# Graph attention and graph convolution: turning rows earlier in the slot, gathering four chunks ahead, and making half of the place one-hots on ScalarE

## What was changed

TensorE turns the rows of chunk g+2 right behind the edge products, ahead of the first pair's count. GpSimd gathers and splits four chunks ahead rather than three, two gathers on each side of its first subtraction, and its second subtraction comes first for chunk g+3. ScalarE's order in a slot is changed to match. Of pairs in buffer k = 1, ScalarE makes the place one-hots, a slot ahead, as relu(1 - |lo - iota|): four Abs activations into a buffer `away` and one Relu over all four. VectorE makes them only for k = 0, and does its one-hot of destinations (L1282) ahead of the marks.

```diff
+        one_col = sb("one_col", [128, 1])
+        away = bufP[0:P, 4900:5400].rearrange("p (t j c) -> p t j c", t=2, j=JA)
# GpSimd
-            def gather_x(q, g):
-                pool.wait_ge(s_idx_x, g + 1)
-                pool.sem_inc(s_pad, 1)
-                for j in range(G):
+            def gather_x(q, g, js):
+                if js[0] == 0:
+                    pool.wait_ge(s_idx_x, g + 1)
+                    pool.sem_inc(s_pad, 1)
+                for j in js:
...
             def slot(q, g):
-                if within(g + 2):
-                    part3(q, g + 2)
-                if within(g + 3):
-                    gather_x(1 - q, g + 3)
-                    rest1(1 - q, g + 3)
...
+                if not (isinstance(g, int) and g == -2):
+                    part3(1 - q, g + 3)
+                gather_x(q, g + 4, (0, 1))
+                rest1(q, g + 4)
+                gather_x(q, g + 4, (2, 3))
# ScalarE
-            def slot(i, q, pairs):
+            def places(m, k, seen):
+                act.wait_ge(s_counted, m + 1)
+                for t in range(2):
+                    for j in range(JA):
+                        off = act.activation(away[:, t, j, :], iota_p[0:P, :], ACT.Abs, bias=loA[:, bass.ds(2 * m + t, 1), j], scale=-1.0)
+                off.then_inc(s_away, 1)
+                act.wait_ge(s_away, seen + 1)
+                act.activation(ohl[:, k, :, :, :].rearrange("p t j c -> p (t j c)"), away.rearrange("p t j c -> p (t j c)"), ACT.Relu,
+                               bias=one_col[0:P, 0:1], scale=-1.0).then_inc(s_placed, 1)
+
+            def slot(i, q, pairs, ahead):
                 g = 2 * i + q
-                if within(g + 2):
-                    part2(q, g + 2)
-                if within(g + 3):
-                    index_x(i + 1 + q, 1 - q, g + 3)
-                    part1(i + 1 + q, 1 - q, g + 3)
                 if within(g + 1):
                     relu(g + 1, 1 - q)
                 for m, k, seen in pairs:
                     narrow(m, k, seen)
+                if within(g + 3):
+                    part2(1 - q, g + 3)
                 rads(g, q)
                 if within(g + 2):
                     copies(g + 2, q)
+                if within(g + 4):
+                    index_x(i + 2, q, g + 4)
                 for m, k, seen in pairs:
                     if k == 1:
                         puts(m, k)
+                if within(g + 4):
+                    part1(i + 2, q, g + 4)
+                for m, k, seen in ahead:
+                    if k == 1:
+                        places(m, k, seen)
# TensorE
-            def count(m, k):
+            def count(m, k, seen):
                 pe.wait_ge(s_marked, m + 1)
+                if k == 1:
+                    pe.wait_ge(s_placed, seen + 1)
                 pe.wait_ge(s_taken, m + 2)
...
                 edges(q, g)
-                m, k, seen = pairs[0]
-                count(m, k)
                 if within(g + 2):
                     turn(i + 1, q, g + 2, isinstance(g, int) and g == 0)
+                m, k, seen = pairs[0]
+                count(m, k, seen)
# VectorE
+            dve.memset(one_col[:, :], 1.0)
...
-                        dve.tensor_scalar(ohl[:, k, t, j, :], iota_p[0:P, :], loA[:, bass.ds(2 * m + t, 1), j], None, ALU.is_equal)
+                        if k == 0:
+                            dve.tensor_scalar(ohl[:, k, t, j, :], iota_p[0:P, :], loA[:, bass.ds(2 * m + t, 1), j], None, ALU.is_equal)
                         oh_pair = dve.tensor_scalar(ohp[:, k, t, j, :], iota_pair[0:P, :], pairA[:, bass.ds(2 * m + t, 1), j], None, ALU.is_equal)
...
+                one_hot(i, q, g)
                 for m, k, seen in pairs:
                     mark(m, k)
-                one_hot(i, q, g)
```

More of the change, by code:

```diff
@@ L255, in gnn @@
         s_gated, s_values, s_k, s_qk, s_alpha = (sem(n) for n in ("s_gated", "s_values", "s_k", "s_qk", "s_alpha"))
-        s_cnt0, s_marked, s_counted, s_taken, s_narrowed, s_dropped = (sem(n) for n in ("s_cnt0", "s_marked", "s_counted", "s_taken", "s_narrowed", "s_dropped"))
+        s_cnt0, s_away, s_placed, s_marked, s_counted, s_taken, s_narrowed, s_dropped = (sem(n) for n in ("s_cnt0", "s_away", "s_placed", "s_marked", "s_counted", "s_taken", "s_narrowed", "s_dropped"))
         s_adj_st, s_adj_res_st = ([sem(f"{n}{k}") for k in range(2)] for n in ("s_adj_st", "s_adj_res_st"))
@@ L577, in slot @@
             def slot(q, g):
-                if within(g + 2):
-                    part3(q, g + 2)
-                if within(g + 3):
-                    gather_x(1 - q, g + 3)
-                    rest1(1 - q, g + 3)
-            gather_x(0, 0)
-            gather_x(1, 1)
+                if not (isinstance(g, int) and g == -2):
[3 more added lines that the diff above has]
+                gather_x(q, g + 4, (2, 3))
+            for q in range(2):
+                gather_x(q, q, range(G))
             for q in range(2):
@@ L588, in _ @@
                 part3(q, q)
-            gather_x(0, 2)
-            rest1(0, 2)
+            for q in range(2):
+                slot(q, q - 2)
             with pool.Fori(0, IT - 2) as i:
@@ L593, in _ @@
                     slot(q, 2 * i + q)
-            for g in range(NC - 4, NC - 2):
-                slot(g % 2, g)
+            part3(1, NC - 1)
             pool.sem_inc(s_weighted, NV)
@@ L729, in _ @@
             copies(1, 1)
-            slot(0, 0, [])
-            slot(0, 1, two_pairs(0))
-            with act.Fori(1, TWO // 2) as i:
-                for q in range(2):
-                    slot(i, q, two_pairs(2 * i + q - 1))
-            slot(TWO // 2, 0, two_pairs(TWO - 1))
-            slot(TWO // 2, 1, one_pair(TWO // 2, 0))
+            index_x(1, 1, 3)
+            part1(1, 1, 3)
+            part2(0, 2)
+            act.wait_ge(s_qst, 16)
+            places(*two_pairs(0)[1])
+            slot(0, 0, [], two_pairs(1))
+            slot(0, 1, two_pairs(0), two_pairs(2))
+            with act.Fori(1, TWO // 2 - 1) as i:
+                for q in range(2):
+                    slot(i, q, two_pairs(2 * i + q - 1), two_pairs(2 * i + q + 1))
+            slot(TWO // 2 - 1, 0, two_pairs(TWO - 3), two_pairs(TWO - 1))
+            slot(TWO // 2 - 1, 1, two_pairs(TWO - 2), [])
+            slot(TWO // 2, 0, two_pairs(TWO - 1), one_pair(TWO // 2, 1))
+            slot(TWO // 2, 1, one_pair(TWO // 2, 0), [])
             with act.Fori(TWO // 2 + 1, IT - 2) as i:
-                slot(i, 0, one_pair(i - 1, 1))
-                slot(i, 1, one_pair(i, 0))
+                slot(i, 0, one_pair(i - 1, 1), one_pair(i, 1))
+                slot(i, 1, one_pair(i, 0), [])
             for i in (IT - 2, IT - 1):
-                slot(i, 0, one_pair(i - 1, 1))
-                slot(i, 1, one_pair(i, 0))
+                slot(i, 0, one_pair(i - 1, 1), one_pair(i, 1))
+                slot(i, 1, one_pair(i, 0), [])
             for m, k, seen in one_pair(IT - 1, 1):
```

## The program it belongs to

```
# attention, for each edge e = (src, dst)
k = (x[src] * (edge_sh @ Wang_k.T)) @ Wlin_k * (relu(edge_attr @ W1k + b1k) @ W2k)
v = (x[src] * (edge_sh @ Wang_v.T)) @ Wlin_v * (relu(edge_attr @ W1v + b1v) @ W2v)
alpha = per head: q[dst] . Wdot . k
out = segment_softmax(alpha, dst) * v, summed by dst, @ Wout
x = layernorm(x + out)
# convolution, 3 layers on y = x
agg = segment_sum(y[src], dst);  y = batchnorm(relu(relu((y + agg) @ W1 + b1) @ W2 + b2))
out = layernorm(x + y)
```

## Baseline

| | us |
|---|---|
| time, median of 3 runs (lowest, highest) | 2800.46 (2798.89, 2801.24) |
| the profiled execution's own time / its span | 2800.83 / 2799.0 |
| TensorE (PE) busy | 2127.9 (76%) |
| VectorE (DVE) busy | 2075.5 (74%) |
| ScalarE (ACT) busy | 1029.4 (37%) |
| GpSimd (POOL) busy | 1446.3 (52%) |

### Profiler output for the unedited kernel

The page is one execution under the profiler, slowest core; times in us unless marked ns, Lnnn a source line. Parts: engine busy times, 40 slices in busy tenths (PEclk is TensorE's granted clock), DMA queues, the critical chain, the costliest instruction groups (busy, mean ns, idle before and its releaser), DMA issues.

```text
span 2799.0 us, 73957 instructions
## 1 busy us (share of the span) xinstructions
PE 2127.9 (76%) x15819; PEld 1721.5 (62%) x15819; DVE 2075.5 (74%) x6422; ACT 1029.4 (37%) x2105; POOL 1446.3 (52%) x1458
## 2 busy tenths in 40 slices
PE   3277777778777777777777777785369997989895
PEld 2167766667766676666766766774257776444443
DVE  4679999999999999999999877774777777020204
ACT  1045555555555555555555555550010001010101
POOL 4356666666666666666666777760048884000000
PEclk8579999999999999999999999995579998999997
DMA  3444444444444444444444444444347775334241
GB/s 66 56 108 117 117 113 115 117 117 115 112 117 117 116 117 113 115 117 117 117 114 115 120 116 116 110 113 92 42 142 224 225 224 169 138 150 174 115 184 36
DMA packets 395383, 344.07 MB, mean 123 GB/s; under 512 B 284796, under 2 KB 325184, under 8 KB 392639
## 3 DMA queue, kind: packets, MB, share of 16 engines
q1 hardware_dynamic: 252175, 233.47, 28.7%
q0 software_dynamic: 69056, 54.09, 8.7%
q10 hardware_dynamic: 74096, 55.77, 7.0%
HBM read 236.91 MB, written 105.21 MB: 122 GB/s over the span
## 4 chain that ended last, share of the span: by engine, by line
PE 41%; DVE 24%; issue 15%; DVEq 10%; ACT 5%; DMA 2%; POOL 1%; SPq 0%; ACTq 0%; POOLq 0%
PE bank L1046 12%; PE bank L929 7%; PE bank L938 7%; DVE bufR L1312 5%; ACT bufR L645 4%; PE bank L901 3%; DVE bufR L1311 3%; PE bank L898 3%; DVEq L1481 3%; DVE qk L1290 3%; DVEq L1311 2%; PE bank L919 2%; DVE bufP L1478 2%; DVEq L1312 1%; PE bank L921 1%
## 5 line engine op out<-in xcount | busy, mean ns | idle before, releaser
L564 POOL DMA_INDIRECT xg<-in_x_dram,idx_slot x800 | 977.1, 1221 | 292.7 <-issue 287.1
L1312 DVE TENSOR_SCALAR bufR<-iota_pair,mark_mem 125x250 bf16<-125x250 f16 x1424 | 482.2, 342 | 0.0
L1311 DVE TENSOR_SCALAR bufR<-iota_p,mark_mem 125x125 bf16<-125x125 bf16 x1424 | 471.5, 333 | 0.0
L919 PE MATMUL bank<-W2c,bufA 128*125 128x192 f32 x1600 | 414.8, 343 | 1.5 <-DVE bufP L1275 1.5
L929 PE MATMUL bank<-bufR 125*125 125x250 bf16 x1424 | 235.6, 289 | 234.0 <-DVE bufR L1312 234.0
L921 PE MATMUL bank<-Wlv,bufA 128*125 128x128 f32 x1600 | 363.6, 310 | 0.0
L938 PE MATMUL bank<-bufP,bufR 125*125 125x64 bf16 x2688 | 223.7, 238 | 176.1 <-ACT bufR L645 139.7
L606 POOL TENSOR_TENSOR bufA<-bufR,alpha_em 125x544 f32<-125x544 f32 x224 | 247.6, 1111 | 209.8 <-issue 181.0
L938 PEld LDWEIGHTS bank<-bufP,bufR 125*125 125x125 bf16 x2688 | 198.7, 155 | 224.6 <-issue 103.3
L929 PEld LDWEIGHTS bank<-bufR 125*125 125x125 bf16 x1424 | 154.8, 142 | 266.6 <-issue 264.8
L920 PEld LDWEIGHTS bank<-Wlk,bufA 128*125 128x125 f32 x1600 | 297.6, 198 | 0.0
(11 more groups left out here) (229 smaller groups left out, 3735.4 us busy)
## 6 DMA issues: line engine op xcount, KB each, us to landing
v_table<-bufP SPq DMA_DIRECT2D x200, 272.0 KB, 2.2
bufR<-v_table SPq DMA_DIRECT2D x112, 272.0 KB, 3.0
bufR<-v_table ACTq DMA_DIRECT2D x112, 272.0 KB, 3.1
alpha_em<-adj SPq DMA_DIRECT2D x9, 3125.0 KB, 11.0
bufA<-adj SPq DMA_DIRECT2D x9, 3125.0 KB, 9.8
bufR<-local_dst SPq DMA_DIRECT2D x224, 125.0 KB, 3.1
adj<-bufR SPq DMA_DIRECT2D x358, 62.5 KB
adj<-bufR ACTq DMA_DIRECT2D x356, 62.5 KB
```

What stands on the lines that cost most here:

```text
L564: pool.indirect_dma_start(xg[:, q * G + j, :], None, x, bass.IndirectOffsetOnAxis(ap=idx_slot[:, q, j:j + 1], axis=0)).then_inc(s_x_rows[q ...
L919: pe.matmul(pair_bank(j // 2)[:, j % 2, 0:DK + D], lhsT=hidT[:, q, e], rhs=W2c[:, :], start=True, stop=True)
L1311: dve.tensor_scalar(ohl[:, k, t, j, :], iota_p[0:P, :], loA[:, bass.ds(2 * m + t, 1), j], None, ALU.is_equal)
L1312: oh_pair = dve.tensor_scalar(ohp[:, k, t, j, :], iota_pair[0:P, :], pairA[:, bass.ds(2 * m + t, 1), j], None, ALU.is_equal)
```

## Expected

VectorE was taken to bound the two-pair stage; slots fall to 8.0 us, 0.9 us less in each of 156, 140 us, plus 9 us from one-pair slots, less some microseconds at the edges: 2655 us, 80% between 2590 and 2760 us.

## Timing with the edit

Run time went down by 2.9%.

The changed kernel takes 2722.07 us (median; 2713.78 to 2725.38) against 2799.68 us for the kernel before: ratio 0.9707, 95% interval 0.9686 to 0.9728. It is faster by 78 us; the forecast was 145 us.

What follows compares the result with a forecast made beforehand.

Steps and rivals of the forecast that it cites:

- VectorE sets the length of a two-pair slot, before and after: Two-pair stage: VectorE sets the pace, busy 743.70 of 800 us; afterwards three engines stand near 7.4 us a slot.
- VectorE's 8.26 us of work a slot becomes about 7.4 us: Two-pair slot: VectorE's work falls from 8.26 to about 7.4 us as four of eight place one-hots leave it.
- the forecast's 0.9 us: Two-pair slot: estimated saving on VectorE from moving four one-hots, at most 4 x 0.335 = 1.34 us, less for overlapping neighbours.
- The forecast's 7.3 us a slot for GpSimd's work and gaps: GpSimd, two-pair slot: gathers and their gaps 6.4 us plus about 0.9 us of subtractions, 7.3 us in all.
- ScalarE would need 7.4 to 8.3 us a slot: ScalarE, two-pair slot: 4.8 us work, 1.3 us before L657, and five new operations, together 7.4 to 8.3 us.
- The price of the five new operations: ScalarE, each slot: five added operations cost between 1.3 and 2.2 us, judged by L657 and L645.
- the 1.3 us of waiting ahead of a cast: ScalarE, two-pair slot: 1.3 us before L657, counted on top of 4.8 us of work.
- the strongest way to a slower kernel: ScalarE becomes the bound, keeping half its 2.6 us of TensorE waits: 9.6 us a slot, about 2910 us; slower 0.09.
- TensorE's wait for one-hots was to go mostly: TensorE, two-pair slot: its 1.28 us wait for pair one-hots should mostly go, filled by the turn; nothing added for it.
- The one-pair slots: 44 one-pair slots: may give 0.2 us each, 9 us more, less some microseconds at the loop's edges.
- GpSimd's wait for ScalarE's cast: GpSimd's 147.1 us of waiting for L657 should leave the loop; in one-pair slots this may give 0.2 us each.

## Looking back

### Why the forecast had the sign and about half the size

- **VectorE sets the length of a two-pair slot, before and after: right.** A slot is VectorE's one-hots plus its idle time plus a rest of 4.8 to 5.0 us that hardly moved in any kernel measured: 9.00 us with the new order alone (3.64 + 0.53), 8.74 us with the ScalarE one-hots alone (2.52 + 1.20), 8.43 us with both (3.07 + 0.43), 7.21 us with VectorE's remaining place one-hots left out as well (1.88 + 0.28), 8.03 us with GpSimd's second subtraction left out of the changed kernel (2.68 + 0.45).

- **The main cause of the gain** is that four place one-hots a slot left VectorE while the new order kept the wait that this uncovers from coming back. Neither half does it: the order alone took 2805.8 us and the ScalarE one-hots alone 2784.8 us, against 2801.6 us for the kernel before in the same comparison; both together took 2722.1 us. With the one-hots moved and the old order kept, VectorE's idle time doubled, 0.59 to 1.20 us a slot: on TensorE the turn, the wait for the copy of the turned rows and the second count all came behind the first pair's one-hots, and VectorE idled 0.96 us a slot for that count. With both halves its idle time was 0.43 us, 0.10 us of it for that count. Which of the new order's moves does this was not taken apart.

- **The step that failed: "VectorE's 8.26 us of work a slot becomes about 7.4 us".** It became 566.77 us in 71 slots, 8.0 us. The first part is the size of the four one-hots: by the distance between starts of undisturbed instructions they are worth 4 x 0.163 = 0.65 us, and the forecast's 0.9 us was cut down from their mean duration of 0.335 us, which already held stretches of standing still beside GpSimd's instructions. The second part the forecast put at nothing: the time by which GpSimd holds VectorE's one-hots. It was 0.49 us a slot before, all beside gathers, and 0.65 us after (0.48 us beside gathers, 0.16 us beside GpSimd's second subtraction, of which the one-hots of the kernel before were free). So a slot lost 0.65 us of instructions and 0.16 us of idle time (0.59 to 0.43 us), and got back 0.16 us of holding and some 0.12 us elsewhere on VectorE: 0.53 us less, where the forecast had 0.9 us.

- **What the subtraction cost.** With it left out of the changed kernel, the holding fell from 0.65 to 0.24 us a slot, the slot by 0.40 us and the kernel to 2654.1 us, 68 us less. Of that holding 0.16 us lay beside the subtraction itself; the rest is gathers, which hold half as much in that run, 0.24 us; why they do was not taken apart. That this run meets the forecast of 2655 us is luck: the forecast did not reckon with the holding, and here it is half of what it was in the kernel before.

- **GpSimd's work itself was not the limit.** In the changed kernel it waits 1.8 us a slot for the next row numbers, so 0.45 us less of its work should by itself give nothing; and when the subtraction was left out, the fall in VectorE's holding (0.41 us) covers the whole fall of the slot (0.40 us). The forecast's 7.3 us a slot for GpSimd's work and gaps held up: with VectorE's remaining place one-hots left out, GpSimd had work or gaps for 596 of 600 us, and the slot was 7.2 us.

- **How the hold shows in the traces.** Over 145 slots of the changed kernel 556 one-hots took over 60 ns too long; 434 of them ended within 0.13 us of the end of a gather and 105 of the second subtraction. In the kernel before all 668 were at gathers. VectorE's second gated product, a float32 `tensor_tensor` with one input in SBUF and one in PSUM, kept its length: in the changed kernel 42 with a gather's end inside them and 60 beside a subtraction had means of 666 and 665 ns, against 666 ns for the others. The only float32 `tensor_tensor` of the slot with both inputs in SBUF (L1326) did not: 20 beside a subtraction took 0.37 us in the mean, against 0.18 us for all 145 in the run with VectorE's other place one-hots left out, where none lay beside one. The Trainium skill, page "SBUF — State Buffer", section "Who interferes with whom", says that VectorE and GpSimd share a pair of ports, that `tensor_scalar` can run in a mode that takes this pair while `tensor_tensor` has no such mode and contends only with both inputs in SBUF, and that the second to come waits for the whole of the other's instruction. The traces agree for the subtraction: all 60 one-hots of the changed kernel that started beside it ended behind it. Where it fell wholly among one-hots, in 103 of 145 slots, it held them by 0.26 us of its 0.45 us in the median, since one that had begun just ahead of it still got through. For a gather they differ: one-hots keep their undisturbed distance for at least the first 0.55 us of its 1.22 us, 0.9 us in the kernel before, and only the end holds them, by 0.24 us (before) and 0.33 us (after) in the median.

- **ScalarE would need 7.4 to 8.3 us a slot: too high, and harmless.** The price of the five new operations was right: the four Abs and the Relu are 1.27 + 0.71 us in a slot, where the forecast had 1.3 to 2.2 us. But the 1.3 us of waiting ahead of a cast that it added are gone, and with both halves ScalarE is busy 465.27 us in 71 slots, 6.6 us a slot or 78% of the stage; with VectorE relieved further it went through a slot in 7.2 us. That it would become the limit, the strongest way to a slower kernel, did not happen. Its waits for the turned rows, 1.9 us a slot before, went to nothing. Nor did Abs cost a load of function tables: the trace shows two of 1.28 us in the whole run, before and after. The Trainium skill, page "ScalarE: Activation LUTs", section "Table sets: the hidden batching unit", says that abs and relu are in every set; that agrees.

- **TensorE's wait for one-hots was to go mostly: half right, and harmless.** It went from 1.28 to 0.65 us a slot, but 0.47 us of waiting for VectorE's sum of the first count came up beside it. TensorE still runs out of work before VectorE is ready. With VectorE relieved further its idle time ahead of the counts fell to 6.0 of 600 us, so it follows VectorE's pace and does not set it.

- **The one-pair slots came out as forecast, 0.19 us each for 0.2 us; the reason is not shown.** GpSimd's wait for ScalarE's cast, which was to give this, is gone there too, but GpSimd now waits for row numbers in its place, so the wait need not be what the slots gained by.

- **Left open: 13 us behind the slots.** The weighting loop, whose code the change does not touch, took 10.40 us per eight steps instead of 9.95 us, steadily, so 12 us in all. The new order alone and the run without VectorE's place one-hots had 9.95 us, the ScalarE one-hots alone and the run without the subtraction 10.40 us. So it goes neither with the order nor with ScalarE's one-hots. The slow ones are the three kernels in which VectorE makes twelve one-hots in a two-pair slot; what decides it was not tried.

### What to carry to other kernels

Work taken from the engine that sets the pace counts only as far as the order lets that engine start its next piece earlier: look for the wait that the relieved engine will run into, and move that at the same time. Price short 16-bit instructions of VectorE by the distance between starts in a quiet stretch, not by mean duration, and look at what GpSimd does meanwhile: a GpSimd instruction that comes to lie under them can cost nearly half of a gain (68 of 146 us here, by leaving it out), although GpSimd itself has time to spare.

### What the runs showed of the hardware

- Relief can be worth more than the instructions removed. Leaving VectorE's other four place one-hots out of the changed kernel shortened its stretch of one-hots by 1.19 us, of which 0.65 us are the instructions. The time held beside GpSimd's instructions fell from 0.65 to 0.30 us, and the wait for TensorE's first count at the end of the stretch, 0.2 us, went. Why the shorter stretch meets GpSimd's instructions so much less was not taken apart.
- TensorE's granted clock differed between the kernels. In the two-pair stage it was 0.96 before, 0.93 after, 0.88 with the new order alone and 1.00 in the run with the shortest slots. In the changed kernel it was 0.50 from 1002 to 1005 us, the lower of its two levels (1.2 and 2.4 GHz), behind a wait of 0.45 us: two products of L942 take 0.84 us there and 0.49 us a slot later, at 1.00.

```profile
1000.79 0.65 PE L954 MATMUL bank<-bufR 125*125 125x250 bf16 x4 [0.45 <-DVE bufR L1351]
1001.39 0.81 PE L931 MATMUL bank<-bufR,W_st 96*128 96x500 bf16 x2
1001.99 0.62 PE L933 MATMUL bank<-bufR,W_st 96*128 96x500 bf16 x1
1002.41 0.84 PE L942 MATMUL bank<-W2c,bufA 128*125 128x192 f32 x2
...
1010.63 0.49 PE L942 MATMUL bank<-W2c,bufA 128*125 128x192 f32 x2
```

VectorE's idle time was not longer at the lower clock (0.53 us a slot at 0.88, 0.59 us at 0.96), but no run changes the clock alone, so what it cost is not shown.
